# Opening sums a block ahead and normalisation inside the steps of a 128-step graph scan

## Chip, cores and metric

The kernel runs on one core of a Trainium2 chip. The metric is the device time of one execution in microseconds (us), the median of the runs shown. Engines are named as in the profile: PE is TensorE (PEld its weight loads), DVE is VectorE, ACT is ScalarE, POOL is GpSimd, SP issues the DMAs.

## The reference

Four graph layers follow each other on 64 graphs of 128 nodes with 128 features, each with a residual and a layer normalisation over the features. The change touches the fourth alone, a scan over the nodes that updates h in place:

```
dinv = where(d != 0, 1/d, 0);  norm_adjT = swapaxes(adj, 1, 2) * dinv[:, :, None]
def step(h, i):
    x, row = h_e[:, i], norm_adjT[:, i]
    x_par = einsum('bj,bjd->bd', row, h)                     # mixes all nodes
    r, z = split(x @ W_ioux.T + b_ioux + x_par @ W_iouh.T + b_iouh, 2, axis=1)
    r, z = sigmoid(r), sigmoid(z)
    hc = tanh(x @ W_coux.T + b_coux + x_par * r @ W_couh.T + b_couh)
    return h.at[:, i].set(z * x_par + (1.0 - z) * hc)
x = layernorm(x + scan(step, x, arange(128)))
```

Node i's sum mixes old rows of nodes not yet visited with new rows of those visited, so step i+1 needs step i.

## The kernel before

The first 757 us of the execution are the other three layers and the third's finish; the scan is `gated_scan`. It has 4 spans of 32 nodes (SPAN), each of 4 blocks of 8 nodes (S); a step n of a span is node s of block p. State is kept features by graphs (128 x 64).

An **opening** starts each span. PE multiplies the 32 columns of the edges (`adj_span`, cut by POOL in `cut_edges`) with the rows X of all nodes (L1967, 64 graphs in 4 groups of 16, banks `TILED`). ACT and DVE copy the results out (L1689, L1804), PE turns them (`turn_base`, L1957), DVE scales them by the inverse degrees into `sums` (L1808, L1811), and copies the first sum into `x_par(0)` (L1814). X must hold the new rows of the spans before: each finished block is transposed (`turn_block`, L1916), copied to `h_nm` by ACT (`lay_rows`, L1682) and carried into X by a DMA (L1655).

A **step** is a ring through the engines. PE: gates r, z from x_par (L1896). ACT: sigmoid of r (L1695) and z (L1698). DVE: xr (L1824). PE: candidate gate from xr (L1896). ACT: tanh hc (L1701). DVE: late (L1776), fresh (L1777), the next x_par (L1782). Beside it DVE forms h_new (L1787) and its products with the next up to nine nodes' edge weights, the "far product" (L1793), which stands ahead of the next xr in DVE's queue. POOL forms x_near (L1734), adds the far product's first row to the next sum (L1743, for which DVE's early, L1844, waits) and the rest to later sums (L1750), and builds step matrices for the block corrections (`build`, L1717). At the end of a step PE fills its free time with `keep_busy` (L1923), a product that nobody reads. Block corrections are added on DVE (L1840) at s = 2 or 7 of some blocks.

After a span's last step DVE adds the residual to its four blocks (L1858), takes statistics (L1861) and moments (L1867), POOL forms the reciprocal root (L1759, L1762), DVE normalises (L1872), and SP stores the results (L1643). All of it stands in DVE's queue ahead of the next opening's copies. Each engine's order is written out by hand; there is no planner.

Of the kernel before, what the change touches and what calls it, by code (L numbers as in the profile page):

```python
# [19 lines left out]
P = 128  # L20
# [1503 lines left out]
def gated_scan(nc, dram, X, adj, keep, space, x_fm, consts, ahead, near_coefs, x_kept, kept, out):  # L1524

    with ExitStack() as ctx:
# [23 lines left out]
        spare = sb("spare4", [P, 1])  # L1550
# [10 lines left out]
        BASE = (TURN, OWN)  # L1561
        FOUR = P // SPAN
# [13 lines left out]
        def gate_column(banks, n):  # L1576

            p, s = divmod(n, S)
            return ps[:, banks[p % 2], s * B:(s + 1) * B]
# [18 lines left out]
        var_eps, rstd_ready, normed = sem("var_eps4"), sem("rstd4_ready"), sem("normed4")  # L1598

# [27 lines left out]
        def _(sp):  # L1627
# [6 lines left out]
            def load_kept(span):  # L1634
                for p in range(BLOCKS):
                    block = span * BLOCKS + p
                    sp.dma_start(result[:, p].rearrange("p g d -> p (g d)"),
                                 by_node(x_kept[block * S:(block + 1) * S])).then_inc(kept_in, 16)

            def store(span):  # L1640
                for p in range(BLOCKS):
                    block = span * BLOCKS + p
                    sp.dma_start(by_node(out[block * S:(block + 1) * S]),  # L1643
                                 result[:, p].rearrange("p g d -> p (g d)")).then_inc(stored, 16)
                sp.wait_ge(stored, (span + 1) * BLOCKS * 16)

            sp.wait_ge(kept, 16 * 8)
            load_kept(0)
            for span in range(P // SPAN):
                for p in range(BLOCKS):  # L1650
                    block = span * BLOCKS + p

                    sp.wait_ge(h_nm_ready, 2 * (block + 1))
                    sp.wait_ge(base_done, (span + 1) * NG)
                    sp.dma_start(by_node(X[block * S:(block + 1) * S]),  # L1655
                                 h_nm[:, p].rearrange("p g d -> p (g d)")).then_inc(rows_in, 16)
# [3 lines left out]
                    if p == BLOCKS - 1:  # L1660

                        sp.wait_ge(rows_in, 16 * (block + 2))
# [4 lines left out]
                sp.wait_ge(normed, span + 1)  # L1667
                store(span)
                if span + 1 < P // SPAN:
                    load_kept(span + 1)  # L1670

        @block_of_engines.scalar
        def _(act):
            def lay_rows(block, p):

                act.wait_ge(h_turned, block + 3)
                if p == 0:

                    act.wait_ge(rows_in, block * 16 + 16)
                    act.wait_ge(added, block + 1)  # L1680
                for half in range(2):
                    nc.scalar.copy(h_nm[:, p, 2 * half:2 * half + 2].rearrange("p g d -> p (g d)"),  # L1682
                                   ps[:, TURN, half * 2 * P:(half + 1) * 2 * P]).then_inc(h_nm_ready, 1)

            for span in range(0, P // SPAN):

                for g in range(0, NG, 2):
                    act.wait_ge(base_done, span * NG + g + 1)
                    nc.scalar.copy(base_rows[:, 0], ps[:, TILED[0], :]).then_inc(rows_even, 1)  # L1689
                act.wait_ge(bias_ready, 1)  # L1690
                for n in range(SPAN):
                    p, s = divmod(n, S)
                    turn = span * SPAN + n + 1
                    act.wait_ge(r_done, turn)
                    nc.scalar.activation(gate_column(R, n), gate_column(R, n), ACT.Sigmoid,  # L1695
                                         bias=bias[:, 0:1]).then_inc(r_ready, 1)
                    act.wait_ge(z_done, turn)
                    nc.scalar.activation(gate_column(Z, n), gate_column(Z, n), ACT.Sigmoid,  # L1698
# [7 lines left out]
                    if s == 0 and p:  # L1706
                        lay_rows(span * BLOCKS + p - 1, p - 1)
                lay_rows(span * BLOCKS + BLOCKS - 1, BLOCKS - 1)

        @block_of_engines.gpsimd  # L1710
        def _(pool):
# [12 lines left out]
            builds = {p * S + s + half: (pair, half) for (p, s), pair in when.items() for half in range(2)}  # L1724
            for span in range(0, P // SPAN):
                for n in range(SPAN):
# [26 lines left out]
                    if p == BLOCKS - 1 and span + 1 < P // SPAN:  # L1753
                        cut_edges(nc, adj_span, adj, keep, span + 1, s, span_cut)

                for p in range(BLOCKS):
                    block = span * BLOCKS + p
                    pool.wait_ge(moments_ready, block + 1)
                    nc.gpsimd.tensor_tensor(mv[:, p, :, 1], mv[:, p, :, 1], consts["eps"][:, 0:NG],  # L1759
                                            ALU.add).then_inc(var_eps, 1)  # L1760
                    pool.wait_ge(var_eps, block + 1)
                    nc.gpsimd.tensor_tensor(rstd[:, p], mv[:, p, :, 1], consts["minus_half"][:, 0:NG],  # L1762
                                            ALU.pow).then_inc(rstd_ready, 1)

        @block_of_engines.vector
        def _(dve):
            nc.vector.tensor_tensor(bias[:], bias_x[:], bias_h[:], ALU.add).then_inc(bias_ready, 1)

            def after_tanh(span, n):
# [7 lines left out]
                nc.vector.scalar_tensor_tensor(out=fresh[:], in0=gate_column(Z, n), scalar=1.0, in1=hc[:, n % 2],  # L1777
# [19 lines left out]
            dve.sem_inc(added, 1)  # L1797
            for span in range(0, P // SPAN):
                dve.wait_ge(inverse_in, span * 16 + 16)
                for g in range(NG):  # L1800
                    graphs = slice(g * GB, (g + 1) * GB)
                    if g % 2:
                        dve.wait_ge(base_done, span * NG + g + 1)
                        nc.vector.tensor_copy(base_rows[:, 1], ps[:, TILED[1], :]).then_inc(rows_odd, 1)  # L1804
                    if g:
                        before = slice((g - 1) * GB, g * GB)
                        dve.wait_ge(base_turned, span * NG + g)
                        nc.vector.tensor_tensor(sums[:, :, before], ps[:, BASE[(g - 1) % 2], :].rearrange("p (b i) -> p i b", i=SPAN),  # L1808
                                                inverse_fm[:, :, before], ALU.mult).then_inc(base_read, 1)
                dve.wait_ge(base_turned, span * NG + NG)  # L1810
# [366 lines left out]
```

## Time and profile before

| | |
|---|---|
| median of 3 runs | 1158.76 us (1157.07 to 1159.28) |
| profiled execution | 1161.37 us, span 1159.6 us |
| busy over the span | PE 86%, DVE 74%, POOL 47%, ACT 44% |
| chain that ended last, largest shares | DVE 13%, PE 8%, POOL 7% |
| granted PE clock over the span, mean | 0.923 of 2.4 GHz |

A timeline row below has the start of an instruction in us from the span's start, its length, engine, line, operation, tiles and shapes, and in brackets the engine's idle time ahead of it with what ended that. Rows that follow each other closely overlap, since an engine's instructions are pipelined.

### The profile page before, as it was taken

What the parts mean: (1) busy time and instruction counts of PE and PEld (TensorE: products, weight loads), DVE (VectorE), ACT (ScalarE), POOL (GpSimd) and SP (SyncE); (2) the same over time, 40 slices, a digit from 0 to 9 for tenths busy, and PEclk for the clock granted to TensorE, in tenths of its full rate; (3) what the DMA queues carried; (4) which work ended last, traced back from release to release, by engine and by line L of the source; (5) the groups of instructions that cost most, each with busy time, mean ns of one, the idle gap of its engine ahead of it and who ended that gap; (6) DMA issues with size and microseconds to landing.
All of it is one profiled execution on the core that took longest, in us unless ns stands there. A gap on an engine that the chain in (4) does not pass through costs nothing. (4 is left out here: it accounts for less than half of the span.)

```text
span 1159.6 us, 24642 instructions
## 1 busy us (share of the span) xinstructions
PE 998.6 (86%) x8413; PEld 656.4 (57%) x8413; DVE 856.1 (74%) x2855; ACT 505.2 (44%) x1254; POOL 546.6 (47%) x809
## 2 busy tenths in 40 slices
PE   8999999999999999995949972589868878986883
PEld 4565656565565656563737862456545645654551
DVE  3667777777777787776456999577887887788886
ACT  3444444444444444443316767533424423342441
POOL 2233534333343534343016655655736745573662
PEclk9999999999999999997988995586999988699997
DMA  5012110202011110100003005405443352544331
GB/s 166 3 40 61 39 41 17 74 10 74 20 56 32 38 44 15 57 15 10 14 29 54 2 14 189 186 3 125 119 143 106 76 141 75 120 116 142 70 79 48
DMA packets 74543, 77.22 MB, mean 67 GB/s; under 512 B 30705, under 2 KB 52529, under 8 KB 73905
## 3 DMA queue, kind: packets, MB, share of 16 engines
q1 hardware_dynamic: 73553, 75.14, 24.3%
q8 instruction: 67, 1.10, 0.4%
q14 instruction: 59, 0.48, 0.2%
q10 hardware_dynamic: 864, 0.49, 0.1%
HBM read 60.03 MB, written 11.38 MB: 62 GB/s over the span
## 5 line engine op out<-in xcount | busy, mean ns | idle before, releaser
L456 POOL TENSOR_TENSOR zh<-z,h 128x512 f32<-128x512 f32 x64 | 96.7, 1510 | 218.4 <-ACT z L391 218.4
L595 DVE TENSOR_TENSOR n<-n,z 128x512 f32<-128x512 f32 x80 | 71.6, 895 | 51.5 <-ACT n L401 51.2
L585 DVE SCALAR_TENSOR_TENSOR n_pre<-ps,b_hh,r 128x512 f32<-128x512 f32 x80 | 59.6, 745 | 65.4 <-ACT r L389 65.4
L389 ACT ACTIVATE r<-ps,b_rz 128x512 f32<-128x512 f32 x80 | 55.0, 687 | 118.5 <-PE ps L731 118.4
L1750 POOL TENSOR_TENSOR hn<-hn,far 128x256 f32<-128x256 f32 (+7 forms) x116 | 87.9, 758 | 13.0 <-DVE hn L1840 13.0
L391 ACT ACTIVATE z<-ps,b_rz 128x512 f32<-128x512 f32 x80 | 55.0, 687 | 82.3 <-PE ps L735 82.3
L1695 ACT ACTIVATE ps<-ps,bias 128x64 f32<-128x64 f32 x128 | 37.2, 290 | 106.4 <-PE ps L1896 106.4
L686 PEld LDWEIGHTS ps<-h,w_hh 128*128 128x128 f32 x256 | 48.6, 190 | 61.2 <-issue 61.2
L731 PE MATMUL ps<-agg_sb,w_both 128*128 128x512 f32 x160 | 83.0, 600 | 0.0
L733 PE MATMUL ps<-agg_sb,w_both 128*128 128x512 f32 x160 | 81.7, 592 | 0.0
L735 PE MATMUL ps<-agg_sb,w_both 128*128 128x512 f32 x160 | 81.7, 592 | 0.0
L1734 POOL TENSOR_TENSOR x_near<-x_near,coefs 128x64 f32<-128x64 f32 x124 | 45.0, 363 | 72.4 <-DVE x_near L1782 39.6
L387 ACT COPY agg_sb<-ps 128x512 f32<-128x512 f32 x80 | 46.9, 586 | 71.4 <-PE ps L719 71.4
L1701 ACT ACTIVATE hc<-ps,bias 128x64 f32<-128x64 f32 x128 | 40.1, 313 | 86.1 <-PE ps L1896 86.1
L1896 PE MATMUL ps<-xr,wh 128*32 128x64 f32 x1024 | 43.1, 243 | 39.7 <-DVE xr L1824 36.7
L1793 DVE TENSOR_TENSOR far<-coefs,hn 128x576 f32<-128x576 f32 (+6 forms) x120 | 66.8, 557 | 13.3 <-DVE hn L1787 0.9
L686 PE MATMUL ps<-h,w_hh 128*128 128x256 f32 x256 | 76.1, 379 | 0.0
L719 PEld LDWEIGHTS ps<-edges,h_rows 128*128 128x128 f32 x512 | 66.7, 191 | 3.8
L719 PE MATMUL ps<-edges,h_rows 128*128 128x128 f32 x512 | 67.5, 275 | 0.0
L728 PE MATMUL ps<-h,w_hh 128*128 128x512 f32 x128 | 65.5, 594 | 0.0
L705 PE MATMUL ps<-h,w_hh 128*128 128x512 f32 x128 | 65.5, 594 | 0.0
L1743 POOL TENSOR_TENSOR hn<-hn,far 128x64 f32<-128x64 f32 x120 | 38.3, 319 | 53.7 <-DVE far L1793 53.7
(228 smaller groups left out, 2525.1 us busy)
## 6 DMA issues: line engine op xcount, KB each, us to landing
coefs<-near_coefs SPq DMA_DIRECT2D x16, 320.0 KB, 6.8
coefs<-near_coefs SPq DMA_DIRECT2D x16, 288.0 KB, 7.0
h_in<-in_x_fm SPq DMA_DIRECT2D x16, 256.0 KB, 3.9
x_rows<-in_x_nm SPq DMA_DIRECT2D x16, 256.0 KB, 4.1
adj<-in_adj_nm SPq DMA_DIRECT2D x16, 256.0 KB, 3.0
X<-in_x_nm SPq DMA_DIRECT2D x8, 512.0 KB, 4.0
inverse_fm<-inverse_by_node SPq DMA_DIRECT2D x4, 1024.0 KB, 9.2
coefs<-near_coefs SPq DMA_DIRECT2D x16, 256.0 KB, 6.9
```

Source lines behind the costliest of these rows:

```text
L456: nc.gpsimd.tensor_tensor(zh[:, s, :], z[:, s, :], src[:, s, :], ALU.mult).then_inc(zh_ready, 1)
L585: nc.vector.scalar_tensor_tensor(out=n_pre[:, s, :], in0=ps[:, HN[s], :], scalar=b_hh[:, 2:3], in1=r[:, s, :], op0=ALU.add, op1=ALU.mult). ...
L595: nc.vector.tensor_tensor(n[:, s, :], n[:, s, :], z1[:, s, :], ALU.mult).then_inc(n_scaled, 1)
L686: nc.tensor.matmul(ps[:, HN[s], cols], w_hh[:, 2, :], state[:, s, cols], start=True, stop=True)
L705: nc.tensor.matmul(ps[:, R[s], :], w_hh[:, 0, :], state[:, s, :], start=True, stop=False)
L719: one = nc.tensor.matmul(ps[:, SHARED[1 - s], g * P:(g + 1) * P], rows[:, s, g * P:(g + 1) * P], edges[:, s, g * P:(g + 1) * P], start=Tru ...
L728: nc.tensor.matmul(ps[:, Z[s], :], w_hh[:, 1, :], state[:, s, :], start=True, stop=False)
L731: nc.tensor.matmul(ps[:, R[s], :], w_both[:, layer, 0, :], agg_sb[:, s, :], start=False, stop=True).then_inc(r_done, 1)
L733: nc.tensor.matmul(ps[:, SHARED[s], :], w_both[:, layer, 2, :], agg_sb[:, s, :], start=True, stop=True).then_inc(n_done, 1)
L735: nc.tensor.matmul(ps[:, Z[s], :], w_both[:, layer, 1, :], agg_sb[:, s, :], start=False, stop=True).then_inc(z_done, 1)
L1750: nc.gpsimd.tensor_tensor(sums[:, rows], sums[:, rows], far[:, (n - 1) % 2, 1:count], ALU.add).then_inc(far_added, 1)
L1793: nc.vector.tensor_tensor(far[:, n % 2, 0:FARS[n]], coef(n, 1, FARS[n]), h_new[:, p % 2, s].unsqueeze(1).broadcast_to([P, FARS[n], B]), AL ...
```

## The change

Opening sums for spans 1 to 3 are begun in the last block of the span before. POOL cuts the edges earlier (`cuts`: one part at step 14, seven at steps 25 to 30), with the edges from the span's last block set to zero (`keep` is overwritten). In steps 28 to 31 PE multiplies X by `adj_span` (`tiled`) in the place of `keep_busy`; a step later ACT copies the group out (`take_tiled`), and PE turns it into a free bank (`turn_ahead`). The last block's share is added after the span's last step by 16 products of its `h_nm` with a matrix `cross_mat` (`cross`), which ACT builds from the raw edges (`widen`, 16 pieces in the span before). DVE then scales four banks into `sums`. The first span's opening stays.

The normalisation of block k is spread: POOL adds the residual (`add_kept`) in steps 4 and 5 of block k+1, DVE takes statistics in steps 5 and 6 and moments in step 7; POOL takes the root in step 0 of block k+2, DVE forms a shift in step 2, ACT normalises in steps 3 to 5 and SP stores. DVE's pieces stand after the far product and ahead of xr. The last block alone is normalised after the last step, with DVE adding straight from the transposed bank.

```diff
+            def tiled(span, g, bank):
+                for k in range(NG):
+                    for c in range(FOUR):
+                        b = g * GB + k * FOUR + c
+                        one = nc.tensor.matmul(ps[c * SPAN:(c + 1) * SPAN, bank, k * P:(k + 1) * P],
+                                               adj_span[:, b, :], X[:, b, :], start=True, stop=True)
+                one.then_inc(base_done, 1)
...
+            def turn_ahead(span, g):
+                pe.wait_ge(rows_even, 2 + (span - 1) * NG + g + 1)
+                if g == NG - 2:
+                    pe.wait_ge(hc_ready, span * SPAN)
+                for k in range(NG):
+                    one = nc.tensor.matmul(ps[:, opening(span)[g], k * P:(k + 1) * P], base_rows[:, 0, k * P:(k + 1) * P], identity[:],
+                                           start=k == 0, stop=False, skip_group_check=True)
...
+            def cross(span, q):
+                pe.wait_ge(cross_ready, span * FOUR * FOUR)
+                for g in range(NG):
+                    one = nc.tensor.matmul(
+                        ps[:, opening(span)[q], :].rearrange("p (b g i) -> p g b i", g=NG, i=SPAN)[:, g],
+                        h_nm[:, BLOCKS - 1, g, :], cross_mat(span, q)[:, g], start=False, stop=True, skip_group_check=True)
+                one.then_inc(opened, 1)
...
+                    if not last and n > SPAN - BASE_AT + 1:
+                        turn_ahead(span + 1, n - SPAN + BASE_AT - 2)
...
+                    if not last and p == BLOCKS - 1 and s >= BASE_AT:
+                        pe.wait_ge(rows_in, block * 16 + 16)
+                        pe.wait_ge(h_nm_ready, 2 * block)
+                        pe.wait_ge(span_cut, (span + 1) * S + 2 * (s - BASE_AT + 1))
...
+                        tiled(span + 1, s - BASE_AT, (TURN, CORR)[s % 2])
+                if not last:
+                    turn_ahead(span + 1, NG - 2)
                 turn_block(span, BLOCKS - 1)
+                if not last:
+                    turn_ahead(span + 1, NG - 1)
...
+            def measure(block, groups):
+                at = block % BLOCKS
+                dve.wait_ge(added, 2 * block + groups[-1] // 2 + 1)
+                for g in groups:
+                    one = nc.vector.bn_stats(stats[:, at, g, :], result[:, at, g, :])
+                one.then_inc(stats_ready, 1)
...
+            def norm_step(block, s):
+                if s == 2 and block > 1:
+                    shifts(block - 2)
+                if s == 5 and block:
+                    measure(block - 1, (0, 1))
+                if s == 6 and block:
+                    measure(block - 1, (2, 3))
+                if s == 7 and block:
+                    gather(block - 1)
...
                     if n:
                         after_tanh(span, n - 1)
+                    norm_step(span * BLOCKS + p, s)
                     dve.wait_ge(r_ready, turn)
...
+                    if s == 0 and block > 1:
+                        reciprocal_root(block - 2)
+                    if s in (4, 5) and block:
+                        add_kept(block - 1, s - 4)
...
+            widened = {1: {s: (s,) if s < 4 else (8 + s,) for s in range(S)}, 2: {0: (4, 5), 1: (6, 7)}, 3: {0: (8, 9), 1: (10, 11)}}
+            normalised = {3: (0, 1), 4: (2,), 5: (3,)}
...
+                    if ahead_of and n > SPAN - NG:
+                        take_tiled(span + 1, n - SPAN + NG - 1)
+                if ahead_of:
+                    take_tiled(span + 1, NG - 1)
+                    lay_rows(span * BLOCKS + BLOCKS - 1, BLOCKS - 1)
```

PE from the candidate gate of a span's last step to the first gates of the next, before (L1923 is `keep_busy`, L1916 `turn_block`, L1884 the x gates, L1967 edges by X, L1957 `turn_base`):

```order
L1896 MATMUL ps<-xr,wh 32x64 x4
L1923 MATMUL ps<-x_fm,identity 128x384
L1916 MATMUL ps<-identity,hn 128x128 x4
L1884 MATMUL ps<-x_fm,wx 128x128 x8
L1967 MATMUL ps<-X,adj_span 32x128 x32
L1957 MATMUL ps<-identity,hn 128x128 x4
L1967 MATMUL ps<-X,adj_span 32x128 x16
L1957 MATMUL ps<-identity,hn 128x128 x4
L1967 MATMUL ps<-X,adj_span 32x128 x16
L1957 MATMUL ps<-identity,hn 128x128 x8
L1889 MATMUL ps<-x_fm,wx 128x128
L1896 MATMUL ps<-x_near,wh 32x64 x8
```

The same place after, from the end of the last step's z gate (L2097 is `turn_ahead`, L2075 `tiled`, L2041 `turn_block`, L2106 `cross`, L2009 the x gates):

```order
L2097 MATMUL ps<-identity,hn 128x128 x4
L2021 MATMUL ps<-xr,wh 32x64 x4
L2075 MATMUL ps<-X,adj_span 32x128 x16
L2097 MATMUL ps<-identity,hn 128x128 x4
L2041 MATMUL ps<-identity,hn 128x128 x4
L2097 MATMUL ps<-identity,hn 128x128 x4
L2106 MATMUL ps<-x_fm,hn 128x4x32 x12
L2106 MATMUL ps<-hn 128x4x32 x4
L2009 MATMUL ps<-x_fm,wx 128x128 x8
L2014 MATMUL ps<-x_fm,wx 128x128
L2021 MATMUL ps<-x_near,wh 32x64 x8
```

Three of the four edge products have moved into the steps; the fourth, two turnings, 16 cross products and the x gates remain between the steps.

DVE at step 5 of a block, before, from h_new on:

```order
L1787 TENSOR_TENSOR hn<-fresh,ps 128x64
L1793 TENSOR_TENSOR far<-coefs,hn 128x320
L1824 TENSOR_TENSOR xr<-x_near,ps 128x64
L1828 TENSOR_TENSOR ps<-x_near,ps 128x128
L1844 TENSOR_TENSOR early<-hn,ps 128x64
```

And after:

```order
L1877 TENSOR_TENSOR hn<-fresh,ps 128x64
L1883 TENSOR_TENSOR far<-coefs,hn 128x320
L1892 BN_STATS stats<-hn 128x6 x2
L1954 TENSOR_TENSOR xr<-x_near,ps 128x64
L1958 TENSOR_TENSOR ps<-x_near,ps 128x128
L1974 TENSOR_TENSOR early<-hn,ps 128x64
```

Two statistics instructions, which wait for POOL's addition, now stand ahead of xr.

POOL from step 4 to step 5 of the second block of a span, before (it is the same in each span):

```order
L1743 TENSOR_TENSOR hn<-hn,far 128x64
L1750 TENSOR_TENSOR hn<-hn,far 128x320
L1717 TENSOR_TENSOR step_mat<-between,same_graph 128x256
L1734 TENSOR_TENSOR x_near<-x_near,coefs 128x64
L1743 TENSOR_TENSOR hn<-hn,far 128x64
L1750 TENSOR_TENSOR hn<-hn,far 128x256
```

And after (L1800 is `add_kept`):

```order
L1832 TENSOR_TENSOR hn<-hn,far 128x64
L1839 TENSOR_TENSOR hn<-hn,far 128x320
L1782 TENSOR_TENSOR step_mat<-between,same_graph 128x256
L1800 TENSOR_TENSOR hn<-hn 128x256
L1823 TENSOR_TENSOR x_near<-x_near,coefs 128x64
L1832 TENSOR_TENSOR hn<-hn,far 128x64
L1839 TENSOR_TENSOR hn<-hn,far 128x256
L1800 TENSOR_TENSOR hn<-hn 128x256
```

An addition of 256 columns now stands behind the build and ahead of step 5's x_near.

## Rows read from the trace of the kernel before

**Rows 1.** Timeline, all engines: last step of span 0 to first gates of span 1.

```profile
841.45 0.32 PE L1896 MATMUL ps<-xr,wh 128*32 128x64 f32 x8 [0.41 <-DVE xr L1824]
...
842.51 0.22 DVE L1787 TENSOR_TENSOR hn<-fresh,ps 128x64 f32<-128x64 f32 x1
...
842.79 0.75 PE L1916 MATMUL ps<-identity,hn 128*128 128x128 f32 x4 [0.18 <-DVE hn L1787]
...
843.38 1.95 PE L1884 MATMUL ps<-x_fm,wx 128*128 128x128 f32 x16
843.58 0.65 ACT L1682 COPY hn<-ps 128x256 f32<-128x256 f32 x2 [1.42 <-PE ps L1916]
...
850.56 4.89 DVE L1872 TENSOR_SCALAR hn<-hn,mv,rstd 128x128 f32<-128x128 f32 x16 [0.62 <-POOL rstd L1762]
...
850.84 3.19 PEld L1967 LDWEIGHTS ps<-X,adj_span 128*32 128x32 f32 x64 [5.70 <-DMA X<-hn]
...
852.84 0.59 ACT L1689 COPY hn<-ps 128x512 f32<-128x512 f32 x1 [8.62 <-PE ps L1967]
...
854.88 1.08 PE L1967 MATMUL ps<-X,adj_span 128*32 128x128 f32 x32
...
860.25 0.43 PE L1896 MATMUL ps<-x_near,wh 128*32 128x64 f32 x16 [0.79 <-DVE x_near L1814]
```

**Rows 2.** Timeline, all engines: from the scan's last h_new to the end.

```profile
1141.37 0.22 DVE L1787 TENSOR_TENSOR hn<-fresh,ps 128x64 f32<-128x64 f32 x1
...
1142.23 0.87 DVE L1861 BATCH_NORM_STATS2 stats<-hn 128x6 f32<-128x128 f32 x4
...
1147.74 1.07 DVE L1867 BATCH_NORM_AGGREGATE mv<-stats 128x2 f32<-128x6 f32 x15
...
1148.38 1.01 POOL L1762 TENSOR_TENSOR rstd<-mv,minus_half 128x4 f32<-128x4 f32 x1
...
1149.43 1.11 DVE L1872 TENSOR_SCALAR hn<-hn,mv,rstd 128x128 f32<-128x128 f32 x4 [0.62 <-POOL rstd L1762]
...
1154.72 1.88 SPq L1643 DMA_DIRECT2D out_nm<-hn  x4
```

**Rows 3.** Timeline, all engines: one undisturbed step of the last span.

```profile
1118.75 0.29 ACT L1695 ACTIVATE ps<-ps,bias 128x64 f32<-128x64 f32 x1 [0.69 <-PE ps L1896]
...
1118.87 0.44 DVE L1793 TENSOR_TENSOR far<-coefs,hn 128x256 f32<-128x256 f32 x1
...
1119.23 0.21 DVE L1824 TENSOR_TENSOR xr<-x_near,ps 128x64 f32<-128x64 f32 x1
...
1119.49 0.32 PE L1896 MATMUL ps<-xr,wh 128*32 128x64 f32 x8
...
1119.83 0.22 DVE L1844 TENSOR_TENSOR early<-hn,ps 128x64 f32<-128x64 f32 x1 [0.19 <-POOL hn L1743]
...
1120.33 0.23 DVE L1776 TENSOR_TENSOR late<-ps,hc 128x64 f32<-128x64 f32 x1
```

**Rows 4.** Timeline of DVE's far product in step 4, second block, last span.

```profile
1093.02 0.74 DVE L1793 TENSOR_TENSOR far<-coefs,hn 128x384 f32<-128x384 f32 x1
```

**Rows 5.** Timeline of POOL in steps 3 to 5 of the same block.

```profile
1093.29 0.64 POOL L1734 TENSOR_TENSOR x_near<-x_near,coefs 128x64 f32<-128x64 f32 x1
...
1095.02 0.72 POOL L1717 TENSOR_TENSOR step_mat<-between,same_graph 128x256 f32<-128x256 f32 x1
1095.70 0.32 POOL L1734 TENSOR_TENSOR x_near<-x_near,coefs 128x64 f32<-128x64 f32 x1
```

**Rows 6.** Timeline of DVE: start of span 2, its last h_new, start of span 3.

```profile
958.24 0.19 DVE L1814 COPY x_near<-hn 128x64 f32<-128x64 f32 x1
...
1044.48 0.22 DVE L1787 TENSOR_TENSOR hn<-fresh,ps 128x64 f32<-128x64 f32 x1
...
1061.96 0.20 DVE L1814 COPY x_near<-hn 128x64 f32<-128x64 f32 x1
```

**Rows 7.** Windows of PE in span 2: window, us, PE busy, granted clock, DMA share, GB/s.

```profile
1000.00:1004.00 4.00, 4.00 (x63) 0.50 0.00 2
```

More of the change, by code:

```diff
@@ L1683, in lay_rows, with widen, normalise @@
                                    ps[:, TURN, half * 2 * P:(half + 1) * 2 * P]).then_inc(h_nm_ready, 1)
+            def widen(span, b):
+                q, at = divmod(b, FOUR)
+                nc.scalar.activation(cross_mat(span, q)[:, :, at], crossing[:, span - 1], ACT.Copy,
+                                     scale=same_graph[:, b, 0:1]).then_inc(cross_ready, 1)
+            def normalise(block, g):
+                part = result[:, block % BLOCKS, g]
+                at = block % BLOCKS
+                act.wait_ge(shift_ready, block + 1)
+                nc.scalar.activation(part, part, ACT.Identity, bias=shift[:, at, g:g + 1],
+                                     scale=rstd[:, at, g:g + 1]).then_inc(normed, 1)
@@ L1685, in _ @@
+            act.wait_ge(bias_ready, 1)
+            act.wait_ge(crossing_in, 16 * 2 * (P // SPAN - 1))
             for span in range(0, P // SPAN):
[L1687 to L1690, printed above, removed]
+                ahead_of = span + 1 < P // SPAN
                 for n in range(SPAN):
                     p, s = divmod(n, S)
-                    turn = span * SPAN + n + 1
+                    block, turn = span * BLOCKS + p, span * SPAN + n + 1
@@ L1752, in _ @@
                         build(span, *builds[n])
-                    if p == BLOCKS - 1 and span + 1 < P // SPAN:
-                        cut_edges(nc, adj_span, adj, keep, span + 1, s, span_cut)
-                for p in range(BLOCKS):
                     block = span * BLOCKS + p
[L1758 to L1763, printed above, removed]
+                    if s == 0 and block > 1:
+                        reciprocal_root(block - 2)
+                    if s in (4, 5) and block:
+                        add_kept(block - 1, s - 4)
+                    if span + 1 < P // SPAN:
+                        for part in cuts.get(n, ()):
+                            alone(pool, consts["identity_in"])
+                            pool.wait_ge(crossing_in, 16 * 2 * (P // SPAN - 1))
+                            cut_edges(nc, adj_span, adj, keep, span + 1, part, span_cut)
+            reciprocal_root(LAST - 1)
+            reciprocal_root(LAST)
         @block_of_engines.vector
@@ L1876, in _ @@
+            one.then_inc(stats_ready, 2)
+            gather(LAST)
+            shifts(LAST - 1)
+            dve.wait_ge(rstd_ready, LAST + 1)
+            for g in range(NG):
+                one = nc.vector.tensor_scalar(result[:, at, g, :], result[:, at, g, :], mv[:, at, g, 0:1],
+                                              rstd[:, at, g:g + 1], ALU.subtract, ALU.mult)
+            one.then_inc(normed_last, 1)
         @block_of_engines.tensor
@@ L1934, in free_columns @@
                     columns += P * len(gates.get(s, ())) if p + 1 < BLOCKS else 0
+                columns += 640 if p == BLOCKS - 1 and s >= BASE_AT and last is False else 0
                 return max(0, 640 - columns) // B * B
@@ new lines, in _ @@
+            pe.wait_ge(span_cut, S)
+            for g in range(NG):
+                if g > 1:
+                    turn_base(g - 2)
+                tiled(0, g, TILED[g % 2])
+            turn_base(NG - 2)
+            turn_base(NG - 1)
+            for chunk in (1, 5, 2, 6, 3, 7):
+                gates_of_x(0, chunk, (R[0], Z[0]))
+            for span in range(0, P // SPAN):
+                last = span + 1 == P // SPAN
+                if span:
+                    pe.wait_ge(h_nm_ready, 2 * span * BLOCKS)
+                    for q in range(NG):
+                        cross(span, q)
+                    for chunk in (0, 4, 1, 5, 2, 6, 3, 7):
+                        gates_of_x(span * BLOCKS, chunk, (R[side(span, 0)], Z[side(span, 0)]))
+                    pe.wait_ge(sums_ready, span + 1)
```

261 lines of the change are left out of this document (157 added, 104 removed).

## The prediction

> **What bounds the kernel now.** I read the timeline around the first border between two spans first, then the end of the execution, then one step, then POOL's queue, and last the granted clock. The border shows serial work: the last step's candidate gate ends on PE at 841.77 (841.45 + 0.32), and the next span's first gates start at 860.25, 18.5 us later [rows 1]. In between DVE works off the normalisation, 16 instructions in 4.89 us at its end, and PE waits 5.70 us for the DMA that carries the last rows into X. The border before span 3 has the same length: from the last h_new's end (1044.70) to the first x copy (1061.96) it is 17.3 us [rows 6], against 842.73 to about 860.0 at the first [rows 1]. After the last h_new (ends 1141.59) another 18.0 us pass before the span ends at 1159.6 [rows 2].
>
> Inside a step there is no slack to spare. The sigmoid of r ends at 1119.04, the far product at 1119.31, and xr starts at 1119.23, in the tail of the far product [rows 3]. From xr the ring goes on over PE (1119.49), tanh and late (1120.33). So DVE, not ACT, releases xr, by 0.2 us or so, and whatever is put between the two lengthens the step. A second ring, far product to POOL to early, ends at the same time: early waited 0.19 us for POOL, and late follows it by 0.5 us.
>
> The clock matters too. Span 2 takes 86.2 us from its first x copy to its last h_new's start, span 3 takes 79.4 [rows 2, 6], with the same work; in span 2 there is a stretch at the lower level, 0.50 or 1.2 GHz, in which PE is busy 4.00 us of 4 [rows 7]. One such stretch thus costs about 6.8 us.
>
> **The change part by part.** All terms are made against the profiled execution, 1161.4 us; the median of the runs shown is 1158.8, so 2.6 comes off at the end.
>
> *The border.* Take the end of the last candidate gate as zero. PE does the fourth edge product, 1.08 [rows 1], in the place of a filler. Then a turning of four products: the x gates' eight products, recorded as 16, took 1.95, so 0.24 for one and 1.0 for four [rows 1]; it waits for ACT's tanh and copy (0.59), which end at about 1.0, so it ends at 2.1. ACT copies the fourth group to 2.75; beside it PE transposes the block (0.75, to 2.85); ACT lays it in two halves (0.65) to 3.55, while PE does its last turning to 3.8. The 16 cross products take 3.9, to 7.7; DVE scales each bank behind them and ends with the last one about 0.9 later, inside PE's eight x gates (1.95, to 9.65); with the tanh product the first gates start at 9.9. That is 8.6 less than 18.5, three times: **-25.8**. No row shows products of this cross form. The bounds: if they cost like the transposes, 0.75 for four, cross takes 3.0 and the border 9.0 (gain 28.5 in all); if PE were at half clock all through, every PE piece doubles and the border is about 16 (gain 7.5). I take 0.24, as they are products of 128 columns like the x gates. The X rows no longer end the wait: the last rows come through the cross products, and those of the third block are issued a block earlier. Before, PE waited until 850.84 for rows that ACT had laid at 844.23, 6.6 us [rows 1]; from the third block's rows to their use four steps later there are about 9.
>
> *The end.* From h_new's end: transposes 0.85, addition 0.65 (1141.59 to the first statistics at 1142.23), four statistics 0.87, four moments 0.3 (1.07 for 15), root 1.3 with its small addition (1.01 for the power), normalisation 1.1, store 3.9 (from 1154.72, four issues in 1.88, the end at 1159.6: 3.0 behind the last issue, and 0.9 for two issues) [rows 2]. Together 9.0 against 18.0: **-9.0**, sure to within 2.
>
> *VectorE in the steps.* For each block two statistics in step 5 and two in step 6 (0.87 for four, 0.44 for two), four moments in step 7 (0.29), one shift in step 2 (about 0.15; a small operation, no row has this form) [rows 2]. In steps with a block correction (step 2 of three blocks, step 7 of two) DVE waits for POOL ahead of the correction anyway, about as early waited 0.19 [rows 3], so the shift is hidden there and the moments cost 0.1. In a span's last block the far product is short or absent in step 7, so the moments vanish behind the sigmoid. Statistics also wait for POOL's addition: in the second block the build ran 1095.02 to 1095.74 and x_near followed at 1095.70 [rows 5]; the addition (256 columns like the build, 0.72) goes between them and ends at 1096.4, about when the far product ends; I put 0.25 for the signal and the queue. First block of a span (3 times): 0.15 + 0.44 + 0.54 + 0.29 = 1.4. Second and third (8): 0.44 + 0.25 + 0.44 + 0.1 = 1.2. Fourth (4): 0.9. Sum 4.2 + 9.8 + 3.6: **+17.6**. The bounds: nothing at all where other waits cover them (0), and 15 blocks of 1.3 plus 0.7 of waiting (30).
>
> *ACT, POOL and PE in the steps.* ACT's normalisation is four pieces of at most 0.33 (two copies of 256 columns in 0.65 [rows 1]) for 14 blocks; they and `widen` go into the 0.69 us in which ACT waits for r's gate [rows 3], plus 0.2 until xr needs r. Three pieces in one gap, or one or two behind a laid block, are over by about 0.3, three times a span in three spans: **+2.5**; if nothing covered them, 14 x 4 x 0.33 + 48 x 0.33 = 34 would be the end, but the gap is there in each step. POOL's root behind a build (third block, step 0) makes near additions late by 0.2, four times: **+0.8**. PE's edge products replace fillers of nearly their length, and two turnings of 1.0 a span stand ahead of a candidate gate, where xr comes 0.4 late anyway: **+1.0**.
>
> *Contention.* Beside a POOL operation DVE's far product of 384 columns took 0.74, and POOL's x_near 0.64 in place of 0.32 [rows 4, 5]; the 256 columns of the quiet step took 0.44 [rows 3], so 384 alone would be some 0.6. The 30 additions on POOL are new neighbours. I take 0.15 for half of them: **+2**; between 0 and 30 x 0.3 = 9.
>
> The Trainium skill, "SBUF — State Buffer", section "Who interferes with whom", says that a DVE instruction with two SBUF inputs and a GpSimd one that reads SBUF exclude each other for a whole instruction. The far product and the addition are of these kinds, so by that rule an addition that starts first would hold the far product for up to its length. The doubled x_near agrees, the lengthened far product only in part.
>
> Sum: 1161.4 - 25.8 - 9.0 + 17.6 + 2.5 + 0.8 + 1.0 + 2.0 = 1150.5 for the execution like the profiled one, and less 2.6 **1148 us**. The clock is taken as costing what it costs now: the borders lose an idle PE, the steps become longer with the same columns.
>
> **The rivals.** (1) *The pieces cost half*: a step that gets a piece has slack later, since POOL's sum, early's copy and PE's filler are done sooner against it. For it: two rings of equal length meet at late. Against it: xr is in both. Steps then cost 12 and not 24: 1136. (2) *The clock falls more often*, slower. The place is the second half of each block, where the same PE columns are stretched over steps longer by 0.4 of some 2.3 us. For it: such stretches exist in spans 0 and 2 with the work of spans 1 and 3, so the kernel lives at the edge. Against it: spans 1 and 3 have none to speak of, and the borders get denser. A stretch costs 6.8, less some 1.5 of DVE pieces that then lie behind PE. Two more eat the gain of 11; from the third on it is slower; with four more it is +21 - 11: 1169. (3) *The lock*: if half the additions hold the far product for all of 0.72, that is 15 x 0.72 = 11 in place of 2: 1157, no change. The rule named above is its mechanism. (4) *The border stays long*: the chain tiled, copy, turning, copy, laying, cross is serial over two engines; at half clock it gives 2.5 each, not 8.6, which is 1166.
>
> **How the numbers follow.** Chances: forecast 0.57, (1) 0.20, (2) 0.10, (3) 0.08, (4) 0.05. About 0.2% is what a measurement of this kernel can tell from no change. Faster by more: the forecast and (1) nearly whole and half of (3), 0.80; within it 0.05; slower 0.15, which is (2) and (4). The forecast's own bounds: DVE's pieces 10 to 26, border gain 20 to 28, contention 0 to 6 give 1136 to 1159. The range takes in part of (1) and of (3) below and above: 1131 to 1162.
>
> **What would show it.** Borders: about 10 us from the last candidate gate to the next first gates, with PE at 2.4 GHz, and x gates as the last to end. End: about 9 us from the last h_new. Steps: xr directly behind statistics in steps 5 and 6, each longer by 0.4 to 0.7, and a wait for POOL's addition in the second and third block alone. Wrong would be: early or late unmoved while xr is late, far products of 1 us beside POOL's additions, PE waiting for POOL's cuts or for X rows in the last four steps of a span, or long stretches at 0.50 in spans 1 and 3.

## The result, and the profile after

The changed kernel takes 1152.78 us (median of 5 runs, 1151.28 to 1153.68) against 1158.72 (1156.47 to 1159.28): a ratio of 0.9952, with a 95% interval of 0.9938 to 0.9967. It is 5.9 us faster, where 10.8 were forecast (1148 us); the time lies in the range of 1131 to 1162. The profiled execution took 1151.63 us against 1161.37, so it shows a gain of 9.7. The profile of before lay 2.6 above its kernel's median and this one 1.2 below its own, which is the difference between the two gains.

The page's busy times, its row of granted PE clock and the engines' shares of the chain of waits, after:

```profile
PE 1010.8 (88%) x8533; PEld 679.3 (59%) x8533; DVE 830.7 (72%) x2785; ACT 543.6 (47%) x1366; POOL 570.1 (50%) x839
...
PEclk9999999999999999998898995588898799769789
...
PE 16%; DVE 7%; POOL 4%; issue 4%; ACT 2%; DVEq 0%; POOLq 0%; ACTq 0%
```

The chain has moved from DVE to PE. The scan is the last third of the slices, and its clock goes down to 7 and 6 tenths in several of them.

**The border.** Timeline after of the first border, against [rows 1]:

```profile
845.79 0.32 PE L2021 MATMUL ps<-xr,wh 128*32 128x64 f32 x8
...
845.92 1.06 PE L2075 MATMUL ps<-X,adj_span 128*32 128x128 f32 x32
...
847.02 1.16 PE L2097 MATMUL ps<-identity,hn 128*128 128x128 f32 x8
...
848.01 0.64 PE L2041 MATMUL ps<-identity,hn 128*128 128x128 f32 x4
...
848.76 0.65 ACT L1710 COPY hn<-ps 128x256 f32<-128x256 f32 x2
848.91 0.97 PEld L2097 LDWEIGHTS ps<-identity,hn 128*128 128x128 f32 x8 [0.45 <-ACT hn L1732]
...
849.91 2.84 PE L2106 MATMUL ps<-x_fm,hn 128*128 128x128 f32 x24
...
853.48 1.95 PE L2009 MATMUL ps<-x_fm,wx 128*128 128x128 f32 x16
...
855.58 0.43 PE L2021 MATMUL ps<-x_near,wh 128*32 128x64 f32 x16
```

From the end of the last candidate gate (845.79 + 0.32) to the next first gates are 9.47 us, where there were 18.48. The order is the one that the prediction went through, tiled products, turning, transposes, turning, cross products (L2106), x gates, and the longest row shown is a PE row. The two other borders have 9.47 as well, where there were 18.90 and 18.48.

**The end.** Timeline after from the last h_new, against [rows 2]:

```profile
1141.25 0.22 DVE L1877 TENSOR_TENSOR hn<-fresh,ps 128x64 f32<-128x64 f32 x1
...
1142.39 0.69 DVE L1987 TENSOR_TENSOR hn<-hn,ps 128x512 f32<-128x512 f32 x1 [0.91 <-PE ps L2041]
1143.11 0.87 DVE L1991 BATCH_NORM_STATS2 stats<-hn 128x6 f32<-128x128 f32 x4
...
1144.82 1.01 POOL L1811 TENSOR_TENSOR rstd<-mv,minus_half 128x4 f32<-128x4 f32 x1
1145.87 1.12 DVE L1997 TENSOR_SCALAR hn<-hn,mv,rstd 128x128 f32<-128x128 f32 x4 [1.43 <-POOL rstd L1811]
1146.15 1.20 SPq L1658 DMA_DIRECT2D out_nm<-hn  x2
```

The span ends at 1149.8, 8.3 us behind h_new (1141.47), where 18.0 were. Borders and end together give 9.0 + 9.4 + 9.0 + 9.7 = 37.1 us back.

**The steps.** They take most of it away again. From the start of a span's first x copy to the start of its last h_new, the four spans took 331.6 us before (85.58, 80.33, 86.24, 79.41) and take 363.1 after (91.37, 90.12, 92.80, 88.82), 31.5 more. Of these 2.8 are counted in the borders above too, since the first gates now stand 1.18 us behind the x copy in place of 0.25, three times. That leaves 28.7 for the steps. The scan's first x copy came 1.4 us earlier (755.5 against 756.9), in a part that differs as much between the other profiles (754.1 to 756.2): 37.1 + 1.4 - 28.7 is the 9.8 between the two spans. One step with a wait for POOL, step 5 of the third block of span 1, timeline after:

```profile
914.12 0.53 DVE L1883 TENSOR_TENSOR far<-coefs,hn 128x320 f32<-128x320 f32 x1
...
914.27 0.97 POOL L1800 TENSOR_TENSOR hn<-hn 128x256 f32<-128x256 f32 x1
...
915.20 0.32 POOL L1823 TENSOR_TENSOR x_near<-x_near,coefs 128x64 f32<-128x64 f32 x1
915.27 0.49 DVE L1892 BATCH_NORM_STATS2 stats<-hn 128x6 f32<-128x128 f32 x2 [0.62 <-POOL hn L1800]
...
915.67 0.20 DVE L1954 TENSOR_TENSOR xr<-x_near,ps 128x64 f32<-128x64 f32 x1
...
915.93 0.32 PE L2021 MATMUL ps<-xr,wh 128*32 128x64 f32 x8 [1.32 <-DVE xr L1954]
```

The addition on POOL (L1800) started 0.15 us behind the far product, took 0.97 us in place of the 0.72 of 256 columns [rows 5], and DVE's statistics waited 0.62 us for it, with xr behind them; PE stood idle for 1.32. In the scan's profile PE waited over 0.85 us for xr 17 times, 6 times before.

**The clock.** Windows of PE over this step and the next 3 us, after (window, us, PE busy and records, granted clock, DMA share, GB/s):

```profile
914.00:917.00 3.00, 1.68 (x26) 0.94 0.17 60
917.00:920.00 3.00, 3.00 (x38) 0.50 0.28 87
```

PE went to 1.2 GHz right behind the gap of 1.32 us. There are four gaps of this length ahead of xr's products, and windows of 3 us that begin 0.7 to 1.4 us behind them were granted 0.50 to 0.62. They explain a part of the lower clock only: the scan had 116 us at 1.2 GHz, 72 before, and the stretches right behind these four gaps are 34 of the 116. The two longest, of 17 us from 882.5 and 1005.4, have no wait for xr over 0.6 us in the 9 us ahead of them. Of the seven gaps of 1.12 to 1.16 us, two were followed by the lower level within 1.5 us. Windows of spans 1 and 3, before and then after:

```profile
860.00:940.00 80.00, 67.06 (x1188) 0.98 0.41 104
...
1062.00:1141.00 79.00, 65.78 (x1188) 1.00 0.33 70
```

```profile
854.00:944.00 90.00, 76.61 (x1323) 0.85 0.46 120
...
1052.00:1141.00 89.00, 74.92 (x1204) 0.87 0.27 83
```

### The profile page after: what moved, and what is told of

Its sections match the earlier page's. It is cut to its first block and busy times, and to the rows that moved or that the text cites. A ratio compares the mean times of both kernels' runs of the same rounds, so it can differ in the third digit from the quotient of the medians.

```text
span 1149.8 us, 25060 instructions
## 1 busy us (share of the span) xinstructions
PE 1010.8 (88%) x8533; PEld 679.3 (59%) x8533; DVE 830.7 (72%) x2785; ACT 543.6 (47%) x1366; POOL 570.1 (50%) x839
## 5 line engine op out<-in xcount | busy, mean ns | idle before, releaser
L2021 PE MATMUL ps<-xr,wh 128*32 128x64 f32 x1024 | 45.4, 255 | 50.4 <-DVE xr L1954 48.9
L2021 PEld LDWEIGHTS ps<-xr,wh 128*32 128x32 f32 x1024 | 21.8, 117 | 74.6 <-DVE xr L1954 73.6
```

The costliest lines, as they stand in the source:

```text
L2021: one = nc.tensor.matmul(ps[rows, bank, column], wh[:, which, rows], moving, start=False, stop=True, skip_group_check=True)
```

## The experiments

All ratios are against the kernel before on the same chip; its medians there were 1157.6 to 1158.7. The theory to begin with: borders and end gave what was forecast, and the steps lose it to DVE's pieces and to POOL's additions. Rival: the lower clock is the loss and the pieces are only its occasion.

**The change in three layers.** Without the normalisation of all blocks but the last, on every engine (`openings_alone`):

```diff
-                    norm_step(span * BLOCKS + p, s)
...
-                    if s == 0 and block > 1:
-                        reciprocal_root(block - 2)
-                    if s in (4, 5) and block:
-                        add_kept(block - 1, s - 4)
...
-                        for g in normalised.get(s, ()):
-                            normalise(block - 2, g)
```

> The changed kernel with its new openings, but with the normalisation of all blocks but the last left out on every engine (no additions, statistics, moments, roots or scaling; the kept rows are stored as they are). Theory (the openings and the end give 35 us by themselves, and what is left of the cost in the steps, the pieces on ScalarE, POOL and TensorE, is some 5 of it): 1128 to 1131, a few us under the kernel without VectorE's pieces (1135). Rival (the preparation of the openings itself lengthens the last block's steps by more than 2 us a span): 1133 to 1137, no better than the kernel without VectorE's pieces.

1124.32 us, 0.9703 (0.9673 to 0.9734): 34.0 us less than before, more than expected. Its scan had 17 us at 1.2 GHz in place of 72, so a part of this is the clock.

With POOL's and ACT's part, but without DVE's pieces, that is statistics, moments and shifts (`no_pieces`; ACT waits for `added`), and the same with DVE's waits for POOL's addition kept (`waits_only`):

```diff
 def measure(block, groups):
...
-                dve.wait_ge(added, 2 * block + groups[-1] // 2 + 1)
-                for g in groups:
-                    one = nc.vector.bn_stats(stats[:, at, g, :], result[:, at, g, :])
-                one.then_inc(stats_ready, 1)
+                dve.sem_inc(stats_ready, 1)
```

> As the kernel with waits alone, but VectorE doesn't wait for POOL's additions in steps 5 and 6 either (ScalarE waits for them later, where it normalises). Theory (the wait of 0.6 us in step 5 of the second and third block, and the gap on TensorE that goes with it, cost 5 to 8 us): 1132 to 1134. Rival (POOL's additions end in time on the whole): the time of the kernel with waits alone, within 1.5 us.

> The changed kernel, in which VectorE's statistics, moments and shifts are left out of the steps (signals in their place; all blocks but the last are thus not normalised rightly), while its waits for POOL's additions stay. Theory (every piece lies on the ring of the step): 15 blocks lose four statistics (0.87) and up to 0.3 of moments, some 12 to 15 us, so about 1139 where the changed kernel has 1153. Rival (the pieces hide in slack, the lower clock alone lengthens the steps): within 3 us of 1153.

1135.16 us, 0.9803 (0.9777 to 0.9829), and 1139.07, 0.9823 (0.9790 to 0.9855). Differences of medians then give the layers: openings and end -34.0; POOL's additions and roots with ACT's normalisation +10.8; DVE's waits for the additions +3.9, which these intervals don't tell from nothing; DVE's pieces +13.7, from 1139.07 to 1152.78. Together -5.6. By the ratios, each to the kernel before on its own chip, they are -34.4, +11.6, +2.3 and +14.9; each is good to 3 or 4 us. The layers hold the clock as well: the four profiles have 17, 20, 75 and 116 us of the scan at 1.2 GHz.

**DVE's pieces by themselves.** The kernel before, with two statistics of a constant tile behind the far product in steps 5 and 6 of 15 blocks (`before_plus_statistics`):

```diff
+                    if span * BLOCKS + p and s in (5, 6):
+                        for g in range(2):
+                            nc.vector.bn_stats(apart[:, 2 * (s - 5) + g, :], identity[:])
```

> The kernel before with two more statistics instructions on VectorE (of a constant tile, into a tile that nobody reads) behind the far product in steps 5 and 6 of 15 blocks, that is 60 in all, with no wait and nothing taken away. Theory (what stands between the far product and xr lies on the ring): 15 x 0.87 = 13 us at most, some 2 less where a step is bound otherwise, and up to 7 more if the clock falls once more: ratio to before 1.009 to 1.015. Rival (it hides): ratio under 1.003.

1171.77 us, 1.0125 (1.0097 to 1.0154): 13.5 us for 30 pairs, 0.45 a pair. A pair takes 0.44 us (four took 0.87 in [rows 2]). At 2.4 GHz in a third block of a span, from one xr to the next, step 5 went from 2.62 to 3.02 us, step 6 from 2.25 to 2.59, and step 7 lost 0.09, which is 0.33 a pair. So what stands between the far product and xr is paid for the most part; the rest of the mean of 0.45 is probably the clock (granted 0.916 on average in the four runs, 0.927 before).

**POOL's additions by themselves.** The kernel before, with an addition of 256 columns into a spare tile on POOL in steps 4 and 5 of 15 blocks (`before_plus_additions`), and with a memset in the same 30 places, which reads nothing (`before_plus_memsets`):

```diff
+                    if s in (4, 5) and span * BLOCKS + p:
+                        nc.gpsimd.tensor_tensor(apart[:, s - 4, 0:2], adj[:, 0:2], adj[:, 2:4], ALU.add)
```

```diff
+                    if s in (4, 5) and span * BLOCKS + p:
+                        nc.gpsimd.memset(apart[:, s - 4], 0.0)
```

> The kernel before with an addition of 256 columns more on POOL (two constant tiles in SBUF, into a tile that nobody reads) in steps 4 and 5 of 15 blocks, 30 in all, behind the step's other POOL work; nobody waits for them. Theory (VectorE's far product and an addition hold each other up for most of an instruction, and x_near comes late): 7 to 11 us more, ratio 1.006 to 1.010. Rival (the prediction's terms for POOL's queue and for contention, 0.8 and 2): ratio under 1.004.

> The kernel before with a POOL instruction in the same 30 places that writes 512 columns of zeros and reads nothing. If the cost of the additions is POOL's queue alone, it costs as much as they do for each us of POOL time; if it is the reading of SBUF beside VectorE's far product, it costs little (ratio 1.000 to 1.004) and the far product keeps its length of some 0.5 us for 320 columns in step 5.

1167.26 us, 1.0079 (1.0059 to 1.0099), and 1157.32, 1.0005 (0.9979 to 1.0030). Nobody waits for these additions, and they cost 9.2 us; the memsets cost nothing that can be measured. Groups of the scan by line and shape (instructions, then busy us, mean ns, idle), in the kernel before:

```profile
L1793 DVE TENSOR_TENSOR far<-coefs,hn 128x320 f32<-128x320 f32 x16 | 9.1, 570 | 1.7
```

with the additions:

```profile
L1796 DVE TENSOR_TENSOR far<-coefs,hn 128x320 f32<-128x320 f32 x16 | 12.6, 789 | 1.7
...
L1755 POOL TENSOR_TENSOR apart<-adj 128x256 f32<-128x256 f32 x30 | 22.2, 739 | 0.0
```

and with the memsets:

```profile
L1796 DVE TENSOR_TENSOR far<-coefs,hn 128x320 f32<-128x320 f32 x16 | 8.1, 507 | 1.7
...
L1755 POOL MEMSET apart<- 128x512 f32 x30 | 15.8, 525 | 0.0
```

Step 5's far product has 320 columns. Beside additions it takes 789 ns in the mean, 570 in the kernel before, 507 beside memsets. A memset is shorter by 0.21 us, so POOL's queue is not quite the same in both; but 15.8 us of queue at no cost leave little for the queue as such. The same pair in `no_pieces`, where DVE has nothing added, timelines of DVE and POOL:

```profile
907.32 1.06 DVE L1886 TENSOR_TENSOR far<-coefs,hn 128x320 f32<-128x320 f32 x1
908.30 0.21 DVE L1956 TENSOR_TENSOR xr<-x_near,ps 128x64 f32<-128x64 f32 x1
...
907.30 0.72 POOL L1801 TENSOR_TENSOR hn<-hn 128x256 f32<-128x256 f32 x1
907.99 0.57 POOL L1824 TENSOR_TENSOR x_near<-x_near,coefs 128x64 f32<-128x64 f32 x1
```

and in `openings_alone`, where the addition is missing:

```profile
903.44 0.65 DVE L1877 TENSOR_TENSOR far<-coefs,hn 128x320 f32<-128x320 f32 x1
904.01 0.21 DVE L1950 TENSOR_TENSOR xr<-x_near,ps 128x64 f32<-128x64 f32 x1
```

The addition began 0.02 us ahead of the far product, and the far product took 1.06 us in place of 0.65; the same holds for all six additions of this profile that began 0.01 to 0.02 us ahead of a far product of 320 columns. So an operation that isn't on the ring, on an engine that isn't the bound, lengthens the ring by holding DVE's operation. In the step shown for the changed kernel the far product began first, kept its 0.53, and the addition was the one that grew; so it was in all four steps in which the far product led by 0.14 or 0.15 us.

The steps themselves show how pieces and additions add up. Third block of a span, from one xr to the next at 2.4 GHz, median, us:

| | step 5 | step 6 |
|---|---|---|
| before; `openings_alone` | 2.62 | 2.25 |
| `before_plus_memsets` | 2.45 | 2.52 |
| `before_plus_statistics` | 3.02 | 2.59 |
| `before_plus_additions` | 3.04 | 2.43 |
| `no_pieces` | 3.02 | 2.42 |
| changed kernel | 3.43 | 2.59 |

In step 5 a pair of statistics costs 0.40, an addition 0.42 or 0.40, and both together 0.81. In the changed kernel's second and third blocks it takes 3.41 to 3.44 us in all six cases at 2.4 GHz, whether the far product was held (two) or the statistics waited for the addition (four). In the two cases at 1.2 GHz it takes 3.05, as a step 5 of the kernel before does at that level: there pieces and additions lie behind PE's work.

**The clock.** PE gets a filler of 384 columns ahead of its wait for xr in steps 5 to 7 (`filler_ahead`):

```diff
+                    if block and p + 1 < BLOCKS and s in (5, 6, 7):
+                        keep_busy(6 * B)
                     pe.wait_ge(xr_ready, turn)
```

> The changed kernel with one more filler product of 384 columns on TensorE ahead of the candidate gate in steps 5 to 7 of the first three blocks of a span, where TensorE waits for xr. Theory (the gaps that VectorE's pieces make on TensorE drop its clock, and this costs 5 us or more in the steps behind): fewer stretches at 1.2 GHz and 1143 to 1149. Rival (at the lower clock the pieces lie behind TensorE's work anyway, so the clock costs nothing more): 1152 to 1158, as the filler itself delays a gate now and then.

1141.35 us, 0.9860 (0.9838 to 0.9882). Work added to the busiest engine takes 11.4 us off. The mean clock of the execution rises from 0.909 to 0.941, and of the scan's four spans from 0.87, 0.85, 0.78, 0.87 to 0.92, 0.92, 0.96, 0.98. The step of the third block of span 1 again, with the filler: xr of steps 4, 5 and 6, and the window of PE behind step 5's.

```profile
907.96 0.21 DVE L1954 TENSOR_TENSOR xr<-x_near,ps 128x64 f32<-128x64 f32 x1
...
911.39 0.20 DVE L1954 TENSOR_TENSOR xr<-x_near,ps 128x64 f32<-128x64 f32 x1
...
913.98 0.20 DVE L1954 TENSOR_TENSOR xr<-x_near,ps 128x64 f32<-128x64 f32 x1
```

```profile
911.00:914.00 3.00, 2.51 (x41) 1.00 0.32 85
```

Step 5 still takes 3.43 us and step 6 2.59: the pieces and the additions cost there what they did, and PE stays at 2.4 GHz. The scan has 38 us at 1.2 GHz in place of 116. So the clock is a loss of its own in the changed kernel, and PE's idle time ahead of xr in steps 5 to 7 brings on at least a part of it; the 13.7 of DVE's pieces hold a part of it, and how much was not told apart.

**Repairs.** The addition moved ahead of POOL's other work of the step (`add_first`), alone, with the filler, and with a smaller filler:

```diff
+                    if s in (4, 5) and span * BLOCKS + p:
+                        add_kept(span * BLOCKS + p - 1, s - 4)
...
-                    if s in (4, 5) and block:
-                        add_kept(block - 1, s - 4)
```

```diff
-                        keep_busy(6 * B)
+                        keep_busy({5: 6, 6: 4, 7: 2}[s] * B)
```

> The changed kernel with POOL's addition put ahead of the far product's rest and of the build, instead of behind them, in steps 4 and 5; all the rest is as it is. Theory (VectorE waits 0.6 us for the addition in step 5 of eight blocks, and TensorE's gap there drops its clock): the wait goes, 5 us and fewer stretches at 1.2 GHz, 1144 to 1149. Rival (the wait only takes the place of another one, since far_added and x_near then come later): 1152 to 1156.

> Both edits: POOL's addition ahead of the far product's rest and the build, and the filler of 384 columns ahead of the candidate gate in steps 5 to 7. Theory (the wait of 0.6 us in eight steps and the lower clock are two costs): less than each alone, 1134 to 1139. Rival (both only take away the same lower clock): 1140 to 1143, as with the filler alone.

> As the kernel with both edits, with fillers of 384, 256 and 128 columns in steps 5, 6 and 7. Theory (in steps 6 and 7 the filler of 384 delays the candidate gate by up to 0.2 us, in some 22 steps): 2 to 4 us less than with 384 everywhere, 1132 to 1136. Rival (less filler, and the clock falls again): 1138 to 1144.

1145.51 us, 0.9911 (0.9882 to 0.9940); 1141.99, 0.9854 (0.9829 to 0.9879); 1140.06, 0.9839 (0.9821 to 0.9857). The early addition gives 7.3 us alone by the medians, 4.7 by the ratios, whose intervals touch, and nothing measurable beside the filler. The two don't add up, as the rival had it. In the third block the early addition takes step 5 from 3.43 to 2.74 but step 6 from 2.59 to 3.09, so what it gives is for the most part the clock (82 us of the scan at 1.2 GHz), as with the filler. The smaller filler's 1.9 us against 384 columns lie within the intervals; 2 to 4 were expected. The early addition doesn't end the contention either. In `smaller_filler` the build then meets the far product, timelines of POOL and DVE:

```profile
908.21 0.72 POOL L1782 TENSOR_TENSOR step_mat<-between,same_graph 128x256 f32<-128x256 f32 x1
...
908.22 1.05 DVE L1883 TENSOR_TENSOR far<-coefs,hn 128x320 f32<-128x320 f32 x1
```

Last, one of the two statistics of steps 5 and 6 goes from ahead of xr to behind `early` and ahead of `late`, where DVE waits for tanh (`split_statistics`, on top of the smaller filler):

```diff
-                    measure(block - 1, (0, 1))
+                    measure(block - 1, (0,))
...
+                        if s in (5, 6) and span * BLOCKS + p:
+                            measure(span * BLOCKS + p - 1, (2 * (s - 5) + 1,))
```

> The kernel with POOL's addition first and the smaller fillers (1140 us), in which the second statistics instruction of steps 5 and 6 stands behind near_z, ahead of late, instead of ahead of xr. Theory (xr and early are two rings of equal length that meet at late; a piece put ahead of xr leaves VectorE idle by its length ahead of late, so a second one fits there): 30 x 0.15 to 0.2 = 4 to 6 us less, 1134 to 1136. Rival (VectorE's queue is the bound, whichever place a piece has): 1139 to 1141.

1134.32 us (1133.47 to 1135.59), 0.9795 (0.9776 to 0.9815): 2.05% less than before and 1.6% less than the changed kernel. Step 6 of the second block, timeline of DVE:

```profile
910.37 0.44 DVE L1883 TENSOR_TENSOR far<-coefs,hn 128x256 f32<-128x256 f32 x1
910.74 0.28 DVE L1892 BATCH_NORM_STATS2 stats<-hn 128x6 f32<-128x128 f32 x1
910.94 0.20 DVE L1955 TENSOR_TENSOR xr<-x_near,ps 128x64 f32<-128x64 f32 x1
...
911.58 0.23 DVE L1976 SCALAR_TENSOR_TENSOR ps<-ps,coefs 128x64 f32<-128x64 f32 x1
911.72 0.28 DVE L1892 BATCH_NORM_STATS2 stats<-hn 128x6 f32<-128x128 f32 x1
912.01 0.23 DVE L1866 TENSOR_TENSOR late<-ps,hc 128x64 f32<-128x64 f32 x1
```

Moving 30 statistics there gave 5.7 us against `smaller_filler`, 0.19 each, most of what one costs ahead of xr (half of 0.45): between the product behind early (911.58) and late there is room for one.

## Why the prediction was right or wrong

- **Bound and sign: right.** The serial borders were worth what was read from them, and the pieces that DVE got ahead of xr were paid for the most part.
- **Borders, -25.8: right.** 27.4 by the profile. The cross products took 3.74 from end to end (849.91 to 852.59 + 1.06), where 3.9 was put. PE was at 2.4 GHz, and X rows are waited for nowhere in the border. **End, -9.0: right**, 9.7.
- **Openings as a whole.** Borders and end with the turnings (+1.0) and some of ACT's 2.5 make about -33; without the normalisation the kernel gained 34.0, with some help from the clock.
- **DVE's pieces, +17.6 with 2 of waiting: near, and in part by luck.** The differences give 13.7 + 3.9, but over them the scan's time at 1.2 GHz went from 20 to 116 us, so they hold a clock loss that the sum put at nothing. At 2.4 GHz a pair of statistics cost 0.33 in the third block, by which 30 pairs would be some 10 (an estimate), where 30 x 0.44 = 13.2 was put. Rival (1), half the price, is out for the steps as a whole (28.7, not 12), but there is some slack of the kind that it named. The idle time of DVE ahead of the statistics that POOL's addition ended is 2.5 us in the scan, where 8 x 0.25 = 2 were put; it falls on four blocks with 0.61 or 0.62 each.
- **Contention, +2, with POOL's root at 0.8: wrong, and this is the step that failed.** The sum took "0.15 for half of them"; 30 additions alone cost 9.2 us, the upper bound that it named. POOL's and ACT's layer as a whole cost 10.8 where 0.8 + 2 and ACT's part of 2.5 were put. The 0.74 of a far product "beside a POOL operation" [rows 4] was read as the price of overlap; what decides is which of the two starts first, if by 0.02 us, and a held far product takes 1.06. Nor is the cost bound to a held far product: in the changed kernel's step 5 it is the same 0.4 where the addition grows and DVE waits for it.
- **Rival (3), the lock, had the mechanism.** It held half of the additions for 0.72, 11 us, and ended at 1157; the additions cost 9.2, and the kernel took 1152.8, between it and the forecast. The rule behind it, in the Trainium skill, "SBUF — State Buffer", "Who interferes with whom", says that issue order decides who waits, and that a GpSimd instruction that only writes SBUF doesn't contend with a DVE one that has two SBUF inputs. The runs agree with both: 1.06 for the far product where the addition came first, 0.97 for the addition where it came second, and a ratio of 1.0005 for the memsets. In size the hold was a little less than the other's whole length: from 908.22 a full hold for 0.71 and then 0.53 would be 1.24, and the row shows 1.05.
- **ACT, +2.5: its pieces were taken too short**, 0.33 against 0.486 in the mean for the normalisation. In the first three spans steps 1 of the third and fourth blocks take 2.97 us at 2.4 GHz in place of 2.59 and 2.39. `openings_alone`, which has no normalisation, has 2.96 there, and 2.59 and 2.39 in the last span, where ACT has nothing to widen. So this is `widen` behind the laid block, 3 x (0.37 + 0.57) = 2.8 us by itself; what ACT's normalisation costs was not measured apart.
- **The clock, "taken as costing what it costs now": wrong, the second step that failed.** The time at 1.2 GHz in the scan rose from 72 to 116 us. Rival (2) came in part, with the four stretches behind the gaps in the place that it named, and spans 1 and 3 fell from 0.98 and 1.00 to 0.85 and 0.87. It was priced by the stretch, at 6.8 less pieces hidden; a filler gave 11.4 back. It did not make the kernel slower than before: part of the slow PE lies beside what DVE's pieces cost anyway, as the step 5 of 3.05 us at 1.2 GHz in both kernels shows.
- **Profile to median, -2.6.** The sum was 1150.5 for an execution like the profiled one, and the profiled one took 1151.6. Its parts were off in both directions: borders and end 37.1 in place of 34.8, steps 28.7 in place of 23.9, and 1.4 came from ahead of the scan. That the two sums lie so close is luck in part. The rest of the miss against the median is that the profile of before lay 2.6 above its median, as the sum allowed for, and the one after 1.2 below.
- **The bounds: a slip.** Pieces of 26, a border gain of 20 and contention of 6 add up to 1166, not to the 1159 that was written; the range ended at 1162. The measured time is far from either.
- **Signs of wrong.** Far products of 1 us were one, and came, two among 16 of 320 columns in the changed kernel, seven in `no_pieces`. Long stretches at 0.50 in spans 1 and 3 were another, and came, 17 us in span 1 (from 882.5) and 14 in span 3 (from 1073.7). PE waiting for POOL's cuts, or for X rows late in a span, did not show.

## What to carry to other kernels

Work moved out of a serial stretch into a tight ring is paid there for the most part (here 0.33 us for a pair of 0.44), unless it is put into the wait that the ring's own order leaves on that engine: here a piece of 0.28 us was nearly free ahead of `late`, and was not ahead of xr. An elementwise operation with two SBUF inputs on a helper engine was no free neighbour for one on VectorE: whichever of the two started first, the ring lost some 0.4 us here where they met. Where a change opens short gaps on PE, look at the granted clock right behind them before the pieces themselves are blamed, and try a filler.

## What was not expected of the hardware

A gap of 1.32 us on PE, ahead of eight small products in a scan that keeps it busy otherwise, was followed by 1.2 GHz in four of four cases, after 0.7 to 1.5 us. What brought on the other 82 us at that level in the scan stays open. With the filler no wait for xr in the scan was longer than 1.01 us, apart from the first (1.98).

PE also stood still with nothing in the profile that it waited for. One such row after, in a step of span 0's last block:

```profile
841.35 0.25 PE L2021 MATMUL ps<-early,wh 128*32 128x64 f32 x2 [1.41 <-issue]
```

The kernel before has one of 1.22 us (994.08), ahead of the stretch at 0.50 in [rows 7], and `filler_ahead` one of 2.10 us (1030.04). Ten of the thirteen profiles have one or two of over 0.5 us in the scan, 13 in all, and three (`before_plus_statistics`, `before_plus_additions`, `add_first_filler`) have none. In all 13 PE went on 2.4 to 2.6 us behind the start of a packet of 16 KB on the queue q8, which the page lists as "instruction"; for the row above the packet ran from 838.81 to 839.81. So PE was probably waiting for its next instructions; no run tested this.
